# A decoder layer with experts: the expert output product as three products of two-piece operands

**Profiler page.** The page is one execution under the profiler, slowest core; times in us unless marked ns, Lnnn a source line. Parts: engine busy times, 40 slices in busy tenths (PEclk is TensorE's granted clock), DMA queues, the critical chain, the costliest instruction groups (busy, mean ns, idle before and its releaser), DMA issues. The chain is left out here.

```text
span 1599.8 us, 30521 instructions
## 1 busy us (share of the span) xinstructions
PE 1445.2 (90%) x9786; PEld 1006.4 (63%) x9787; DVE 926.4 (58%) x2169; ACT 795.4 (50%) x1625; POOL 666.7 (42%) x708
## 2 busy tenths in 40 slices
PE   3799999999959999869999999999845999999997
PEld 2455555556538888745555655565424888888886
DVE  3677677776726777648777787777441323333332
ACT  1266566655635555415665566566512444444442
POOL 4245454454212333354547657664431323323332
PEclk9699999999989999969999999999867999999999
DMA  7533333233123435433334434443493333333331
GB/s 131 154 94 97 101 101 93 84 101 98 50 64 102 160 127 167 150 115 110 101 98 131 128 112 124 128 137 106 160 385 71 51 48 50 48 49 53 50 51 22
DMA packets 175109, 168.09 MB, mean 105 GB/s; under 512 B 48528, under 2 KB 159504, under 8 KB 173968
## 3 DMA queue, kind: packets, MB, share of 16 engines
q1 hardware_dynamic: 150896, 130.86, 27.6%
q0 software_dynamic: 13296, 17.09, 6.3%
q10 hardware_dynamic: 10800, 18.63, 3.5%
HBM read 101.53 MB, written 65.87 MB: 105 GB/s over the span
## 5 line engine op out<-in xcount | busy, mean ns | idle before, releaser
L984 DVE TENSOR_REDUCE self_maxes<-self_row 128x1 f32<-128x384 f32 (+3 forms) x352 | 214.2, 637 | 98.0 <-PE self_row L500 96.4
L984 DVE TENSOR_REDUCE ffn_maxes<-ffn_row 128x1 f32<-128x384 f32 (+3 forms) x352 | 216.0, 636 | 88.5 <-PE ffn_row L500 87.2
L672 ACT ACTIVATE ffn_probs<-ffn_key 128x512 f32<-128x512 f32 (+1 forms) x352 | 186.2, 558 | 96.8 <-PE ffn_key L512 93.4
L672 ACT ACTIVATE self_probs<-self_key 128x512 f32<-128x512 f32 (+1 forms) x352 | 185.6, 558 | 96.2 <-PE self_key L512 92.5
L1664 POOL DMA_INDIRECT out_dram<-y_sb,expert_meta x71 | 114.7, 1616 | 278.2 <-DVE y_sb L1756 184.7
L1101 POOL TENSOR_SCALAR_AFFINE_SELECT self_probs<-self_probs 128x512 f32<-128x512 f32 x128 | 80.5, 635 | 162.5 <-ACT self_probs L672 162.4
L497 PE MATMUL self_row<-k_rows,self_q_rows 96*128 96x384 bf16 (+3 forms) x512 | 133.2, 314 | 15.4 <-DMA k_rows<-self_parts 12.3
L497 PE MATMUL ffn_row<-k_rows,ffn_q_rows 96*128 96x384 bf16 (+3 forms) x512 | 131.1, 308 | 17.1 <-DVE ffn_maxes L984 10.0
L1723 ACT ACTIVATE y_sb<-expert_ht 128x512 f32<-128x512 f32 x71 | 42.4, 597 | 202.8 <-PE expert_ht L1686 202.8
L1712 PE MATMUL expert_out<-x_sb,y_sb 128*128 x568 | 134.5, 379 | 0.8 <-ACT y_sb L1723 0.8
L512 PE MATMUL ffn_key<-ffn_q_rows,k_rows 98*128 98x256 bf16 (+3 forms) x512 | 129.1, 306 | 6.2 <-DMA ffn_q_rows<-ffn_max 4.7
(11 more groups left out here) (319 smaller groups left out, 3395.8 us busy)
## 6 DMA issues: line engine op xcount, KB each, us to landing
split_weights<-y_sb SPq DMA_DIRECT2D x64, 256.0 KB, 2.6
hidden_w<-split_weights ACTq DMA_DIRECT2D x8, 2048.0 KB, 14.4
self_q_rows<-self_parts SPq DMA_DIRECT2D x192, 64.0 KB, 2.3
k_rows<-self_parts SPq DMA_DIRECT2D x192, 64.0 KB, 2.3
ffn_q_rows<-ffn_parts SPq DMA_DIRECT2D x192, 64.0 KB, 2.3
k_rows<-ffn_parts SPq DMA_DIRECT2D x192, 64.0 KB, 2.3
y_sb<-sorted_rows SPq DMA_DIRECT2D x71, 128.0 KB, 2.1
y_sb<-in_L_ffn_w_dram SPq DMA_DIRECT2D x32, 256.0 KB, 3.4
```

What stands on the lines that cost most here:

```text
L672: act.activation(probs[g % 2][:, at:at + len(heads) * n], key_ps[(u + g) % 2][:, 0:len(heads) * n], ACT.Exp, scale=DK ** -0.5).then_inc(ex ...
L984: dve.tensor_reduce(maxes[g % 2][:, heads[0]:heads[-1] + 1, qt], row_ps[step % ROW_BANKS][:, 0:len(heads) * n].rearrange("p (h n) -> p h n ...
```

**Starting point.**

| what | before |
|---|---|
| time, median of 3 runs | 1601.02 us (1600.24 to 1601.12) |
| the profiled execution: own time, span | 1601.58 us, 1599.8 us |
| busy over the span: PE, DVE, ACT, POOL | 90%, 58%, 50%, 42% |
| cross attention, 500 to 560 us: PE, DVE, ACT, POOL busy | 59.53, 44.56, 33.91, 23.11 us |
| experts, 1300 to 1400 us: PE, DVE, ACT, POOL busy | 100.00, 31.13, 42.24, 31.41 us |
| granted TensorE clock in both stretches | 1.00 |
| experts, 1300 to 1400 us: row load, scatter: issue to landing, median | 2.1 us, 3.8 us |

**Reference program.**

```python
def moe_ff(x, gate_w, w1, w2, w3):          # x: 8 x 512 x 256
    xf = x.reshape(b * t, d)
    topk_scores, topk_idx = jax.lax.top_k(xf @ gate_w, TOPK)       # 2 of 8 experts
    topk_probs = jax.nn.softmax(topk_scores, axis=-1)
    weight = jnp.sum(one_hot(topk_idx, EXPERTS) * topk_probs[..., None], axis=1)
    h = silu(einsum('td,edh->eth', xf, w1)) * einsum('td,edh->eth', xf, w2)   # w1, w2: 8 x 256 x 512
    out_e = einsum('eth,ehd->etd', h, w3)                                     # w3: 8 x 512 x 256
    return einsum('etd,te->td', out_e, weight).reshape(b, t, d)
```

**Change tried.** Cross attention also splits w3: 48 chunks in place of 32, two in every other slot. w3's hi and lo pieces are loaded from DRAM during the attention of the feed-forward block, over x_sb and y_sb; the lo piece of the last expert is loaded at its end. In the expert stage the transposed hidden rows are split (ScalarE copies hi, VectorE subtracts), and the output product is three products of pieces. For room, rows, hidden rows and transposed hidden rows have one buffer where they had two, silu and its product share a buffer, and the transposed rows ahead of their split stand in PSUM.

```diff
+    (1, 7): [("top_at", -2, None), ("w3_low", -3, None)],
...
+                def load_low(e):
+                    for i in range(2):
+                        wait_apart(sp, scattered[i], (e + 2 - i) // 2 * 2 * TT * 16, passed["sp"])
+                    sp.dma_start(route["out_w"][1][:, e].bitcast(F32).rearrange("p c n -> p (c n)"),
+                                 out_split_dram[e, :, 1]).then_inc(low_in, 16)
...
                     sp.wait_ge(pads_out, (1 + E_N) * 16)
+                    load_low(NSEQ - 1)
...
-                        if score:
-                            n = c * TT + qt
+                        for n in chunks_of(c * TT + qt) if score else ():
                             act.wait_ge(whole_in[n % 2], (n // 2 + 1) * 16)
                             wait(act, halves_out[n % 2], n // 2 * 32)
                             act.activation(halves[n % 2][0], whole[n % 2], ACT.Copy).then_inc(whole_high, 1)
...
                 def tile(j, k, m):
-                    if not isinstance(j, int) or j + 2 <= MT - 1:
+                    if not isinstance(j, int) or j + 1 <= MT - 1:
                         sp.wait_ge(turned, j + 1)
-                        load(j + 2, k)
+                        load(j + 1, 1 - k)
                     load_meta(j, k, m)
                 load(0, 0)
-                load(1, 1)
...
-                            mm = pe.transpose(ht_ps[0][:, hc * P:(hc + 1) * P], hidden[k][:, hc * P:(hc + 1) * P], ident[:])
+                            mm = pe.transpose(ht_ps[0][:, hc * P:(hc + 1) * P], hidden[:, hc * P:(hc + 1) * P], ident[:])
...
-                        wait(pe, rows_t_done, turn)
+                        wait(pe, rows_low, turn)
...
+                        if isinstance(out, int) and out == 0:
+                            pe.wait_ge(route["low_in"], E_N * 16)
                         for hc in range(HC):
-                            mm = pe.matmul(out_ps[k][:, 0:D], hidden_t[k][:, hc, :], w3[:, e, hc, :], start=(hc == 0), stop=(hc == HC - 1))
+                            for x, y in SPLIT:
+                                mm = pe.matmul(out_ps[k][:, 0:D], hidden_t[x][:, hc, :], w3[y][:, e, hc, :], start=(hc == 0 and x == y),
+                                               stop=(hc == HC - 1 and x == 1))
...
-                        act.activation(hidden_t[k].rearrange("p c n -> p (c n)"), ht_ps[0][:], ACT.Copy).then_inc(ht_done, 1)
+                        act.activation(hidden_t[0][:].rearrange("p c n -> p (c n)"), ht_ps[0][:], ACT.Copy).then_inc(ht_high, 1)
...
-                            ins = act.activation(rows_t32[k][:, kc, :], turn_ps[0][:, kc * P:(kc + 1) * P], ACT.Identity,
+                            ins = act.activation(turned_rows[:, kc, :], turn_ps[0][:, kc * P:(kc + 1) * P], ACT.Identity,
...
+                    if out is not None:
+                        dve.wait_ge(ht_high, out + 1)
+                        dve.tensor_tensor(hidden_t[1][:].rearrange("p c n -> p (c n)"), ht_ps[0][:],
+                                          hidden_t[0][:].rearrange("p c n -> p (c n)"), ALU.subtract).then_inc(ht_done, 1)
                     if turn is not None:
                         dve.wait_ge(rows_high, turn + 1)
```

More of the change, by code:

```diff
@@ L206 @@
     (1, 6): [("top", -2, None), ("w3", -2, None)],
-    (1, 7): [("top_at", -2, None)],
+    (1, 7): [("top_at", -2, None), ("w3_low", -3, None)],
     (1, 8): [("expert_of", -2, None)],
@@ L337, in attention_phase @@
             sorted_dram, expert_in, split_dram = route["sorted_dram"], route["in"], route["split_dram"]
+            out_split_dram, low_in = route["out_split_dram"], route["low_in"]
             MADE_ALL = 4
@@ L455, in body @@
                                     sp.wait_ge(stream_out, (b + 1) * 16)
-                                    sp.dma_start(x_sb[:, tiles(b), :], w["w3"][b].rearrange("(c p) n -> p c n", p=P)).then_inc(expert_in, 16)
+                                    sp.dma_start(route["out_w"][0][:, b].bitcast(F32).rearrange("p c n -> p (c n)"),
+                                                 out_split_dram[b, :, 0]).then_inc(expert_in, 16)
+                                elif job == "w3_low":
+                                    load_low(b)
                                 elif job[:2] == "mt":
@@ L1197, with cross_phase @@
 CROSS_STEPS = 3
-def cross_phase(nc, mem, rest, consts, x_sb, y_sb, w, ctx_dram, past_sems, w_hidden, split_dram):
+def cross_phase(nc, mem, rest, consts, x_sb, y_sb, w, ctx_dram, past_sems, w_hidden, w_out, split_dram, out_split_dram):
     ident, minus_half = consts["ident"], consts["minus_half"]
@@ L1256, in cross_phase, with chunks_upto, chunks_of, chunk_at @@
         whole_high, whole_low = sem("whole_high"), sem("whole_low")
-        CHUNKS = 2 * E_N * KC
-        assert CHUNKS == NSEQ * TT
+        PER_EXPERT = 2 * KC + 2
+        CHUNKS = PER_EXPERT * E_N
+        def chunks_upto(slot):
+            return slot + (slot + 1) // 2
+        assert chunks_upto(NSEQ * TT) == CHUNKS
+        def chunks_of(slot):
+            return range(chunks_upto(slot), chunks_upto(slot + 1))
+        def chunk_at(n):
+            e, i = divmod(n, PER_EXPERT)
+            if i < 2 * KC:
+                return w_hidden[i // KC][e, i % KC * P:(i % KC + 1) * P, :], [split_dram[e, :, k, i // KC, i % KC, :] for k in range(2)]
+            half = i - 2 * KC
+            return (w_out[e, half * 2 * P:(half + 1) * 2 * P, :].rearrange("(c p) d -> p c d", p=P),
+                    [out_split_dram[e, :, k, half * HID:(half + 1) * HID] for k in range(2)])
         def slots(c, kind):
@@ L1289, in load_whole @@
                     wait(sp, whole_low, n - 1)
-                    sp.dma_start(whole[n % 2], w_hidden[n // KC % 2][n // (2 * KC), n % KC * P:(n % KC + 1) * P, :]).then_inc(whole_in[n % 2], 16)
+                    src = chunk_at(n)[0]
+                    dst = whole[n % 2]
+                    if len(src.shape) == 3:
+                        dst = dst.rearrange("p (c d) -> p c d", c=2)
+                    sp.dma_start(dst, src).then_inc(whole_in[n % 2], 16)
                 def store_halves(n):
                     sp.wait_ge(whole_low, n + 1)
-                    for k in range(2):
-                        sp.dma_start(split_dram[n // (2 * KC), :, k, n // KC % 2, n % KC, :], halves[n % 2][k].bitcast(F32)).then_inc(halves_out[n % 2], 16)
+                    for k, dst in enumerate(chunk_at(n)[1]):
+                        sp.dma_start(dst, halves[n % 2][k].bitcast(F32)).then_inc(halves_out[n % 2], 16)
                 load_whole(0)
@@ L1300, in _ @@
                     for qt in range(TT):
-                        n = c * TT + qt
-                        if n >= 0:
+                        for n in chunks_of(c * TT + qt) if c >= 0 else ():
                             store_halves(n)
@@ L1527, in body @@
                         for qt in range(TT):
-                            n = c * TT + qt
-                            pool.wait_ge(whole_high, n + 1)
-                            pool.tensor_tensor(halves[n % 2][1], whole[n % 2], halves[n % 2][0], ALU.subtract).then_inc(whole_low, 1)
+                            for n in chunks_of(c * TT + qt):
+                                pool.wait_ge(whole_high, n + 1)
+                                pool.tensor_tensor(halves[n % 2][1], whole[n % 2], halves[n % 2][0], ALU.subtract).then_inc(whole_low, 1)
                 each_body(pool, body)
[L1540 to L1550, removed]
 def make_route(nc, ctx, mem):
@@ L1556, in keep @@
         return mem.take(f"route_{n}", shape, dt)
+    needed = dict(tile_expert=keep("tile_expert", [1, MT + 1], I32), tile_row=keep("tile_row", [1, MT + 1], I32),
+                  ln2_scale=keep("ln2_scale", [P, KC]), ln2_shift=keep("ln2_shift", [P, KC]), over=Memory(nc, mem.at, mem.at + HID * 4))
     return dict(
-        tile_expert=keep("tile_expert", [1, MT + 1], I32), tile_row=keep("tile_row", [1, MT + 1], I32),
-        ln2_scale=keep("ln2_scale", [P, KC]), ln2_shift=keep("ln2_shift", [P, KC]), gate=keep("gate", [P, KC, E_N]),
+        needed,
+        gate=keep("gate", [P, KC, E_N]),
         stats=keep("stats", [P, TT, 6]), mv=keep("mv", [P, TT, 2]), var=keep("var", [P, TT]), root=keep("root", [P, TT]), neg=keep("neg", [P, TT]),
@@ L1569, in make_route, with expert_phase @@
         padded=keep("padded", [P, E_N]), padded_i=keep("padded_i", [P, E_N], I32), n_tiles=keep("n_tiles", [P, E_N]),
-        tiles_upto=keep("tiles_upto", [P, E_N]), **{"in": ctx.enter_context(nc.semaphore("expert_in"))})
-def expert_phase(nc, mem, consts, y_sb, w3, route, sorted_dram, out_rows):
+        tiles_upto=keep("tiles_upto", [P, E_N]), low_in=ctx.enter_context(nc.semaphore("low_in")), **{"in": ctx.enter_context(nc.semaphore("expert_in"))})
+def expert_phase(nc, mem, consts, y_sb, route, sorted_dram, out_rows):
     ident = consts["ident"]
@@ L1583, in sb @@
             return [mem.take(f"expert_{n}{i}", shape, dt) for i in range(2)]
```

(49 more changed lines are left out.)

**Forecast.** The prediction took TensorE's busy time to bound the expert stage: 1601 us - 32 (output product) + 3 (stage start) + 2 (cross attention's pieces) = 1574 us, 8 times in 10 within 1566 to 1587 us.

**Outcome.** Change in run time: +2.0%.

| what | before | after |
|---|---|---|
| time, median of 4 runs | 1601.07 us | 1633.42 us (1629.04 to 1635.7) |
| ratio | | 1.0201, 95% interval 1.0181 to 1.022 |
| the profiled execution: own time, span | 1601.58, 1599.8 us | 1632.74, 1631.0 us |
| busy over the span: PE, DVE, ACT, POOL | 90%, 58%, 50%, 42% | 88%, 59%, 49%, 42% |
| cross attention, 500 to 560 us: PE, DVE, ACT, POOL busy | 59.53, 44.56, 33.91, 23.11 us | 51.75, 36.61, 27.88, 25.64 us |

A forecast was written before the change was run, and what follows sets the result against it.

The forecast's parts named there:

- Sixteen more pieces, both engines have room, 2 us.: Cross attention: 16 more pieces, each 0.63 us of ScalarE and 1.28 us of GpSimd, were to cost 2 us.
- The way to a slower kernel: Cross attention: extra pieces hold ScalarE up and show in full, 31 us, with 5 at the start 1605 us; slower 0.04.
- The output product, 1.89 to 1.44 us: Expert stage: twelve matmuls 0.12 us apart replace eight PE records, saving 0.45 us per tile, 32 us over 71 tiles.
- Saved PE time is saved time: Expert stage: TensorE never rests, a tile costs its PE instructions, about 5.2 us; savings count until another chain binds.
- The scatter: Expert stage: 3.8 us to landing plus about a microsecond allows a period of about 4.8 us; jitter may lose some gain.
- the hidden product: Expert stage: the product of silu and b, ending at 1404.89, just fits ahead of transposes moving from 1405.44 to about 1405.0.
- the start: Start of the expert stage: the single row buffer costs about 3 us, with the last low piece of w3 ahead.
- the single row buffer: Expert stage: its load is back more than 1 us before its transposes, but costs about 3 us at the start.
- the split of the hidden rows: Expert stage: ScalarE, then VectorE make the low piece during the 2.8 us of the a and b products, which hides it.

**Why the prediction was wrong.**

The main cause of the outcome: in cross attention ScalarE waited 73.2 us for weight chunks to land, where it had waited 1.3 us, and cross attention grew from 236.9 to 278.6 us. That growth of 41.7 us is more than the whole loss of 32 us; the expert stage took 9.9 us of it back, where 29 us had been forecast.

**"Sixteen more pieces, both engines have room, 2 us."** This is the step that failed and turned the gain into a loss: cross attention grew by 41.7 us where 2 had been counted. It counted the busy time of ScalarE and GpSimd and not the time in which a chunk's buffer comes free. A buffer goes from load to ScalarE's copy, GpSimd's subtraction, two stores and the next load; there were two, and the first slot of every sequence now takes both. GpSimd's subtractions stood behind its bias add, which waits for the normalization, so the next loads were issued about 9 us after the copies had begun, and ScalarE, in its order, stood 5.8 us in the sequence read from the trace and held VectorE and TensorE. Two runs show it. With a third buffer, and all the work left in, the kernel took 1598.15 us and cross attention 244.4 us; with two buffers and only the bias add moved behind the subtractions, 1600.00 and 246.0 us. With the sixteen chunks left out the kernel took 1594.34 us. So the extra work costs at most some 7 us, and 34 us came of the waiting. Part of these 34 is not TensorE standing: its matmuls in cross attention were busy 227.0 us in place of 212.5, at a mean granted clock of 0.89 in place of 0.93, and with the third buffer 212.9 us again.

Without the sixteen chunks the kernel was still 20 us above the forecast of 1574 us. The gain in the expert stage is the second term that missed, and the steps below say where.

**The way to a slower kernel.** It was named in the right place (extra pieces hold ScalarE up in its order) with 1605 us, but it was priced by the work, 16 x 1.91 = 31 us. ScalarE is not held for GpSimd's 1.28 us of a piece as such; it is held when a load comes late, and those waits were not in the sum. That 31 us is of the size of the 41.7 us measured is chance, as the two count different things. The order of GpSimd's program, which made the loads late, stood in the kernel's text and did not enter the prediction.

**The output product, 1.89 to 1.44 us.** The new term was right: 1.41 us from its first start to the next transposes. The old one was mis-sized. 1.89 us is the busy time of eight merged records; by its first start, 1403.93, and that of the transposes behind it, 1405.66, the old product took 1.73 us. So 0.32 us a tile was there to gain, not 0.45: 23 us over 71 tiles, not 32. The Trainium skill, Perfetto Trace Analysis, section "Summary: the profiler window per engine type", says that the end which the profiler reports for TensorE is an estimate. This trace is in keeping with that, as the reported end of the old product lies 0.16 us behind the start of the transposes; whether that is the estimate or a true overlap, no run here shows.

**Saved PE time is saved time.** Not all of it: the mean distance from one tile to the next fell by 0.18 us, from 5.20 to 5.02, over 68 tiles 12.6 us. The shortest tiles did fall by 0.30 us, from 5.14 to 4.84. But where every fourth tile had taken 0.2 us more before, every second now takes 0.3 to 0.4 us more, with TensorE waiting for no other engine. When TensorE read the expert index into registers at the start of a step (in the kernel with three chunk buffers), three tiles of four took about 4.8 us, and one hold remained, once per turn of the loop of four tiles: 5.3 to 5.6 us in that tile. The mean only fell from 5.01 to 4.97 us. The Trainium skill, Runtime: NRT & Kernel Launch, section "Instruction fetch mechanics", says that a taken branch out of the fetched pages stalls the engine until the target is fetched. A hold once per turn of the loop would fit that, but no run here isolates it, so its cause stays open.

**The scatter, the hidden product and the start.** The scatter (3.8 us to landing) did not set the period: tiles of 4.82 us ran, and from 1300 to 1500 us TensorE waited for nothing but its own issue, so neither the single row buffer nor the split of the hidden rows held it. The product of silu and b ended at 1401.76, ahead of the transposes at 1402.21, as forecast. The start cost 2.8 us up to the first transposes of the experts and 1.7 us more to the third tile's, 4.5 us against a forecast of 3.

With the long waits taken away the change is worth little: 0.25%, within 0.1 and 0.4%, with three buffers (1598.15 us, with the kernel before at 1602.74 us in the same runs).

**What to carry to other kernels.**

Before work is added to an engine "with room", follow one buffer round its whole loop (load, copy, subtraction, store, next load) and see what stands in front of each link on its in-order engine; room in busy time did not show it here. If a step on the helping engine waits for something else, as the bias add here for the normalization, put it behind the links of the loop, or add a buffer. And take what a product costs from the distance of starts, not from the busy time of merged records.

**What the runs showed of the hardware.**

While TensorE stood, its granted clock fell as well: from 560 to 620 us its mean was 0.91 of full speed in the changed kernel, where the kernel before, busy throughout, had 1.00. The columns are start and end, length, busy time and instructions of PE, PEld, DVE, ACT and POOL, then the granted clock, the DMA share and GB/s; the changed kernel, first that stretch and then single microseconds of it:

```profile
560.00:620.00 60.00, 52.58 (x312) 45.50 (x311) 35.27 (x86) 27.82 (x56) 22.00 (x16) 0.91 0.56 181
...
594.00:595.00 1.00, 0.00 (x0) 0.00 (x0) 0.38 (x1) 1.00 (x5) 0.77 (x1) 1.00 1.03 364
...
598.00:599.00 1.00, 1.00 (x4) 0.74 (x3) 0.44 (x2) 0.41 (x1) 0.00 (x0) 0.50 0.30 109
...
603.00:604.00 1.00, 1.00 (x11) 1.00 (x10) 0.63 (x1) 0.34 (x1) 0.00 (x0) 1.00 0.82 270
```

TensorE stood from 593 to 596 us; then its clock was 0.50 (1.2 in place of 2.4 GHz) up to 602 us, although it was busy again, and 1.00 from 603 on. So a wait cost more than its own length. The first of the projection products that waited took 545 ns on average from 480 to 760 us, where it had taken 411 ns.

Also unexpected: with the shorter output product, holds of 0.3 to 0.6 us in TensorE's own stream of instructions stood out, where the kernel before had shown one of 0.2 us in every fourth tile. The place of the index read changed one of them; the cause of the one per turn of the loop was not isolated.
